# Adaptive feed-forward kernel with a ternary weight: the weight's preparation regrouped, and one tile of the projection moved behind the last third passes

### Which function is being tuned?

```python
q_emb = relu(cond @ W3 + b3)                       # 16 batches, 512 features
v_sum = sum(x, axis=1, keepdims=True)              # x: 16 x 256 x 512, n = 256
h = relu(((n * x + v_sum) * q_emb[:, None, :]) @ W2 + b2)
x_q = where(h > 0.33, 0.5, where(h < -0.33, -0.5, 0.0))      # h >= 0: 0.5 or 0
w_q = where(weight > 0.2, 0.6, where(weight < -0.2, -0.6, 0.0))
out = x + einsum('bsd,od->bso', x_q, w_q + rram_variation)   # weights 512 x 512
```

### Which lines change?

The weight is loaded ahead of the variation. GpSimd no longer scales the variation by 1/0.6. VectorE makes the ternary weight in two operations a half (before: two that also added the variation), then adds the variation in a third; each transpose waits for both halves. The lower parts of batches 4 and 5 (4 operations each on GpSimd) become one VectorE operation each. The projection's scale changes accordingly. In the last block, tile 3 of the projection of block 6 and its `finish` come behind the third passes.

```diff
+            for q in range(QUADS):
+                sp.dma_start(w_in[q * BLK:(q + 1) * BLK], weight_split[q]).then_inc(s_w, DMA)
             for q in range(QUADS):
                 sp.dma_start(r_in[q * BLK:(q + 1) * BLK], rram_split[q]).then_inc(s_r, DMA)
-            for q in range(QUADS):
-                sp.dma_start(w_in[q * BLK:(q + 1) * BLK], weight_split[q]).then_inc(s_w, DMA)
...
-            sp.wait_ge(s_ternary, 2)
+            sp.wait_ge(s_wsum, 2)
             load_res(1)
...
-            pool.wait_ge(s_r, QUADS * DMA)
-            for r in range(0, OB, OB // 4):
-                nc.gpsimd.tensor_scalar(r_in[:, r:r + OB // 4], r_in[:, r:r + OB // 4], 1.0 / SC_W, None, ALU.mult
-                                        ).then_inc(s_r_over, 1)
...
-            split(4)
-            split(5)
...
+            def rest(n):
+                s, cols = slot_of(n)
+                dve.wait_ge(s_cut, n - FIRST + 1)
+                nc.vector.tensor_tensor(x_lo[:, s, :, cols], xT[:, s, :, cols], x_cut[:, n % 2],
+                                        ALU.subtract).then_inc(s_x_lo, KD)
...
-            def add_ternary(h):
+            def compare_weight(h):
                 rows = slice(h * OB // 2, (h + 1) * OB // 2)
                 dve.wait_ge(s_w, QUADS * DMA)
-                dve.wait_ge(s_r_over, 2 * (h + 1))
-                nc.vector.scalar_tensor_tensor(r_in[:, rows], w_in[:, rows], TH_W, r_in[:, rows],
-                                               ALU.is_gt, ALU.add).then_inc(s_upper, 1)
-                dve.wait_ge(s_upper, h + 1)
-                nc.vector.scalar_tensor_tensor(r_in[:, rows], w_in[:, rows], -TH_W, r_in[:, rows],
-                                               ALU.is_lt, ALU.subtract).then_inc(s_ternary, 1)
+                nc.vector.tensor_scalar(w_below[:, rows], w_in[:, rows], -TH_W, None, ALU.is_lt).then_inc(s_below, 1)
+                dve.wait_ge(s_below, h + 1)
+                nc.vector.scalar_tensor_tensor(w_in[:, rows], w_in[:, rows], TH_W, w_below[:, rows],
+                                               ALU.is_gt, ALU.subtract).then_inc(s_ternary, 1)
+
+            def sum_weight(h):
+                rows = slice(h * OB // 2, (h + 1) * OB // 2)
+                dve.wait_ge(s_r, QUADS * DMA)
+                dve.wait_ge(s_ternary, h + 1)
+                nc.vector.scalar_tensor_tensor(r_in[:, rows], w_in[:, rows], SC_W, r_in[:, rows],
+                                               ALU.mult, ALU.add).then_inc(s_wsum, 1)
...
             def transpose_weight(h):
-                dve.wait_ge(s_ternary, h + 1)
+                dve.wait_ge(s_wsum, 2)
...
             cut(4)
-            add_ternary(0)
+            compare_weight(0)
             cut(5)
-            add_ternary(1)
+            rest(4)
+            rest(5)
+            sum_weight(0)
+            compare_weight(1)
+            sum_weight(1)
             transpose_weight(0)
...
                 finish(b - 1, 2)
-                finish(b - 1, 3)
+                if b < BLOCKS - 1:
+                    finish(b - 1, 3)
                 for m in range(KD - 1):
                     hidden(b, m)
             hidden(BLOCKS - 1, 3)
+            finish(BLOCKS - 2, 3)
...
-                for c in range(TILES):
+                for c in range(TILES - 1):
                     project(b - 1, c, out_ps[c], every).then_inc(s_out_ps, 1)
+                if b < BLOCKS - 1:
+                    project(b - 1, TILES - 1, out_ps[TILES - 1], every).then_inc(s_out_ps, 1)
                 for m in range(KD):
                     third_pass(b, m)
+            project(BLOCKS - 2, TILES - 1, out_ps[TILES - 1], every).then_inc(s_out_ps, 1)
```

More of the change, by code:

```diff
@@ L120, in adaln_ffn_kernel @@
         r_in = blocks_view(slice(TILES, 2 * TILES))
+        w_below = wT[:].rearrange("p j n -> p (j n)").rearrange("p (n f) -> p n f", f=FQ)
         w2_cut = x_cut[:].rearrange("p h k n -> p (h k n)").rearrange("p (k m c) -> p k m c", k=KD, m=KD)
@@ L184, in adaln_ffn_kernel @@
         s_out = sem("out_tile_ready")
-        s_r_over = sem("rram_over_weight_scale")
-        s_upper = sem("weight_above_added")
-        s_ternary = sem("weight_below_less_sum")
+        s_below = sem("weight_below_compared")
+        s_ternary = sem("weight_ternary_ready")
+        s_wsum = sem("weight_summed")
         s_wT = sem("weight_transposed")
@@ L513, in finish @@
                 dve.wait_ge(s_out_ps, TILES * b + c + 1)
-                nc.vector.scalar_tensor_tensor(tile, out_ps[c][:], -SC_X * SC_W, tile, ALU.mult, ALU.add).then_inc(s_out, 1)
-            def add_ternary(h):
+                nc.vector.scalar_tensor_tensor(tile, out_ps[c][:], SC_X, tile, ALU.mult, ALU.add).then_inc(s_out, 1)
+            def compare_weight(h):
                 rows = slice(h * OB // 2, (h + 1) * OB // 2)
                 dve.wait_ge(s_w, QUADS * DMA)
-                dve.wait_ge(s_r_over, 2 * (h + 1))
-                nc.vector.scalar_tensor_tensor(r_in[:, rows], w_in[:, rows], TH_W, r_in[:, rows],
-                                               ALU.is_gt, ALU.add).then_inc(s_upper, 1)
-                dve.wait_ge(s_upper, h + 1)
-                nc.vector.scalar_tensor_tensor(r_in[:, rows], w_in[:, rows], -TH_W, r_in[:, rows],
-                                               ALU.is_lt, ALU.subtract).then_inc(s_ternary, 1)
+                nc.vector.tensor_scalar(w_below[:, rows], w_in[:, rows], -TH_W, None, ALU.is_lt).then_inc(s_below, 1)
[8 more added lines that the diff above has]
+                                               ALU.mult, ALU.add).then_inc(s_wsum, 1)
             def transpose_weight(h):
                 rows = slice(h * OB // 2, (h + 1) * OB // 2)
-                dve.wait_ge(s_ternary, h + 1)
+                dve.wait_ge(s_wsum, 2)
                 nc.vector.transpose(wT[:, :, COLS[h]].rearrange("p j (n t) -> p n j t", t=BLK),
@@ L610, in _ @@
                 nc.vector.scalar_tensor_tensor(tile, out_ps[TILES - 1][:, cols] if h == 0 else hid_ps[0][:, cols],
-                                               -SC_X * SC_W, tile, ALU.mult, ALU.add).then_inc(s_out, 1)
+                                               SC_X, tile, ALU.mult, ALU.add).then_inc(s_out, 1)
         @block.tensor
```

### What did one profiled run look like?

One profiled execution on the slowest core, in us unless ns is written; L12 is line 12 of the kernel. 1 busy time (PEld: TensorE's weight loads), 2 busy tenths in 40 slices (PEclk: granted clock), 3 DMA queues, 4 the chain that ended last, 5 costly groups with the idle time before them and its releaser, 6 DMA issues.

```text
span 169.7 us, 2209 instructions
## 1 busy us (share of the span) xinstructions
PE 161.6 (95%) x704; PEld 133.8 (79%) x704; DVE 119.9 (71%) x151; ACT 96.5 (57%) x220; POOL 59.7 (35%) x74
## 2 busy tenths in 40 slices
PE   7989999997599999999999999999999999999793
PEld 2888997775489888888888888888888888888583
DVE  3589989899977899974699358944891567035432
ACT  2154699959938996398906983398619700500000
POOL 3000029999994097061504260155106230000000
DMA  5999999999970659704990199205800391014023
GB/s 169 240 251 241 256 214 218 227 226 237 320 256 0 244 167 291 291 0 130 252 363 2 65 234 370 77 4 157 337 2 0 134 298 66 0 62 167 23 111 137
DMA packets 31340, 29.01 MB, mean 171 GB/s; under 512 B 1728, under 2 KB 22496, under 8 KB 31328
## 3 DMA queue, kind: packets, MB, share of 16 engines
q1 hardware_dynamic: 30256, 28.07, 60.9%
q10 hardware_dynamic: 1008, 0.79, 1.5%
q0 software_dynamic: 64, 0.00, 0.0%
HBM read 20.47 MB, written 8.39 MB: 170 GB/s over the span
## 4 chain that ended last, share of the span: by engine, by line
PE 71%; POOL 12%; DVE 10%; issue 1%; DVEq 0%
PE out_ps L666 34%; PE hid_ps L641 13%; PE hid_ps L649 13%; PE hid_ps L635 11%; POOL x_lo L293 5%; POOL w_lo L278 4%; POOL x_res L283 4%; DVE xT L424 3%; DVE x_sum L439 2%; DVE x_cut L464 1%; DVE coef L441 1%; DVE x_sum L477 1%; DVE xT L454 1%; PE hid_ps L666 1%; DVE q_emb L435 0%
## 5 line engine op out<-in xcount | busy, mean ns | idle before, releaser
L293 POOL TENSOR_TENSOR x_lo<-xT,x_cut 128x256 fp32r<-128x256 f32 x48 | 38.0, 826 | 54.7 <-DVE x_cut L491 54.7
L666 PE MATMUL out_ps<-wT_lo,hid 128*128 128x512 f32 (+1 forms) x144 | 50.8, 363 | 0.9 <-issue 0.9
L666 PE MATMUL out_ps<-wT_hi,hid 128*128 128x512 f32 (+1 forms) x144 | 50.7, 363 | 0.0
L514 DVE SCALAR_TENSOR_TENSOR x_res<-out_ps,x_res 128x512 f32<-128x512 f32 x31 | 21.3, 689 | 35.3 <-PE out_ps L666 35.3
L321 ACT ACTIVATE xT<-xT,coef,q_scale 128x256 f32<-128x256 f32 x64 | 33.5, 594 | 6.1 <-DVE coef L441 5.9
L666 PEld LDWEIGHTS out_ps<-wT_lo,hid 128*128 128x128 f32 x144 | 27.2, 189 | 5.5 <-issue 1.3
L424 DVE STREAM_TRANSPOSE xT<-x_in 128x1024 f32<-128x1024 f32 x15 | 30.5, 2041 | 0.7 <-PE hid_ps L679 0.7
L666 PEld LDWEIGHTS out_ps<-wT_hi,hid 128*128 128x128 f32 x144 | 27.2, 189 | 4.3
L349 ACT ACTIVATE hid_ps<-hid_ps 128x512 f32<-128x512 f32 x24 | 13.4, 571 | 28.9 <-PE hid_ps L641 28.9
L328 ACT ACTIVATE junk<-xT,q_emb 128x256 bf16<-128x256 f32 x44 | 21.8, 496 | 6.2 <-DVE xT L424 6.2
L641 PE MATMUL hid_ps<-x_lo,w_lo 128*128 128x512 f32 x96 | 22.9, 390 | 1.7 <-POOL x_lo L293 1.7
(11 more groups left out here) (51 smaller groups left out, 129.2 us busy)
## 6 DMA issues: line engine op xcount, KB each, us to landing
x_res<-in_x SPq DMA_DIRECT2D x8, 1024.0 KB, 6.7
out<-x_res SPq DMA_DIRECT2D x31, 256.0 KB, 2.2
x_in<-in_x SPq DMA_DIRECT2D x20, 256.0 KB, 5.0
x_in<-in_x SPq DMA_DIRECT2D x20, 128.0 KB, 5.1
w_sb<-in_L_cond_W SPq DMA_DIRECT2D x5, 256.0 KB, 5.9
x_res<-in_L_ffn_rram_variation SPq DMA_DIRECT2D x4, 256.0 KB, 5.8
x_res<-in_L_ffn_weight SPq DMA_DIRECT2D x4, 256.0 KB, 6.8
w_sb<-in_L_cond_W ACTq DMA_DIRECT2D x1, 256.0 KB, 2.8
```

Source lines behind the costliest of these rows:

```text
L293: nc.gpsimd.tensor_tensor(x_lo[:, s, k, cols], xT[:, s, k, cols], x_cut[:, n % 2, k], ALU.subtract).then_inc(s_x_lo, 1)
L514: nc.vector.scalar_tensor_tensor(tile, out_ps[c][:], -SC_X * SC_W, tile, ALU.mult, ALU.add).then_inc(s_out, 1)
L666: mm = nc.tensor.matmul(bank[:, cols], hid[:, b % 2, k, c * P:(c + 1) * P], w[:, k, cols], start=(k == 0 and w is wT_lo), stop=(k == KD - ...
```

### How fast was the old version?

| what | us |
|---|---|
| median of 3 runs (lowest to highest) | 172.37 (172.34 to 173.12) |
| the profiled execution: time, span | 171.52, 169.7 |
| PE busy, all of the span | 161.6 (95%) |
| DVE busy, ACT busy, POOL busy | 119.9, 96.5, 59.7 |
| PE's last direct matmul of block 1 ends | 38.73 |
| `x_cut` of batch 6 on DVE, at 58.97, POOL idle | 0.69 |
| `x_df` of batch 4 on DVE, at 57.62, POOL idle | 1.22 |
| `w2_lo` scaled on ACT, all four, ends | 41.70 |

### What was predicted before the run?

From 39 us TensorE was taken as the limit, pausing only for three waits. Later projection +1.0, late VectorE and ScalarE +0.4, filled end wait -0.9 made +0.5 us: 172.9 us, range 171.2 to 174.9.

### Did it help?

The edit cost 0.82% of the run time.

The changed kernel is slower: 173.74 us median (172.46 to 176.74, 22 runs) beside 172.31 us (171.52 to 174.31, 22 runs) of the kernel before on the same chips. The ratio is 1.0082, 95% interval 1.0060 to 1.0103, or 1.4 us. The profiled executions are 173.58 us (span 171.8) and 171.52 us (span 169.7). The mean granted clock of TensorE was between 0.969 and 0.990 in each of the 22 runs of the changed kernel.

What follows compares the result with a forecast made beforehand.

Steps and rivals of the forecast that it cites:

- The waits of TensorE in front of the lower passes go: Block 2: the 1.7 and 0.9 us waits before its lower and upper passes go; lower passes end near 46, not 49.2.
- What is won there turns into a wait for the weight of about 4 us: Before the projection: the 2.6 us won become a wait, as VectorE has the first `wT_lo` at 50.1 instead of 47.0.
- the two levels of price: VectorE's chain to the first `wT_lo`: ends at 51.9 at busy prices, 48.5 with GpSimd idle; 50.1 taken.
- the sum: Whole kernel: +1.0 for the later projection, +0.4 for VectorE and ScalarE, -0.9 for the end, which is +0.5 us.
- The clock stays at 1.00: TensorE around the projection: clock 1.00 so far, a fall priced at nothing and named only for a wait of almost 6 us.
- the slow-side sentence: Before the projection: VectorE at busy prices throughout, `wT_lo` at 51.9, wait almost 6 us, clock may fall, kernel 174.8 us.
- VectorE and ScalarE come out late, for 0.4 us: Before the hidden chunks of block 2: both engines come out 2 us later, with slack of about 1 us, priced at 0.4.
- The end gives 0.9 us: Last block: a tile of eight matmuls fills the 0.9 us wait behind the last third pass, about -0.9 us, same tail.

Runs made afterwards that it cites:

- the weight's part with the wait filled: The changed kernel with the last block in its old order and 15 matmuls on zeroed data in TensorE's wait before the projection: 173.98 us median, ratio 1.0070.

### Why was the prediction right in range and direction, and off in its sum?

The main cause of the slowdown is TensorE's clock. The changed kernel leaves TensorE 3.8 us without work in front of the projection; the granted clock falls from 1.00 to 0.50 (2.4 to 1.2 GHz), and the next 27 matmuls start 0.21 us apart instead of 0.12, which costs 2.64 us. With 15 matmuls on zeroed data put into that wait, and the weight no earlier, the clock stayed at 1.00 and the ratio to the kernel before went from 1.0082 (1.0060 to 1.0103) to 1.0014 (0.9984 to 1.0044): about 1.2 us by the medians, 1.7 by the spans, 2.1 in the traces from the projection's start to the lower passes of block 3. All 26 runs of the changed kernel had a mean clock of 0.969 to 0.990, all 20 with the wait filled, with either end, 0.998 to 1.000. The Trainium skill, TensorE: Matmul & The Clock Gate, section Part 1, gives the same two levels, the lower as that of an engine that was idle; the trace agrees (0.50 behind the 3.8 us wait, 1.00 with it filled).

What the change brings apart from the clock nearly cancels: the weight's part with the wait filled took 1.0070 times the time before, the reordered end alone 0.9923, together 0.999, and the changed kernel with the wait filled 1.0014.

The prediction said 172.9 us (171.2 to 174.9), half a microsecond slower, and gave "slower by over 0.5%" a chance of 0.38, no more than "within 0.5%"; measured were 173.74 beside 172.31. Step by step:

- **The waits of TensorE in front of the lower passes go: right.** `x_lo` was ready at 38.4, and the lower passes began at 42.09 instead of 45.31.
- **What is won there turns into a wait for the weight of about 4 us: right.** It was 3.8 us. VectorE had the first lower part of the weight at 49.60, forecast 50.1, by the two levels of price that it named: 0.69 and 1.22 us with GpSimd idle, 1.2 and 1.6 to 1.8 beside it. The projection started 0.59 us later than before, where the sum had 0.9 to 1.0.
- **The clock stays at 1.00: this step failed.** The sum put nothing for it, though it forecast a wait of about 4 us. The fall stood in the slow-side sentence only, tied to a wait of almost 6 us, and without a price: a start 2.8 us later, +0.4 and -0.9 on 172.4 already give 174.7 of the 174.8 us stated there. A wait of 3.8 us was enough. The missing term is +2.64 us in the trace.
- **VectorE and ScalarE come out late, for 0.4 us: right in mechanism, but it is not in the measured time.** At half clock TensorE itself was so late that they caught up. With the clock kept at 1.00 the lateness showed, as 0.57 us between the projection and block 3.
- **The end gives 0.9 us: mis-sized.** Alone it made the kernel 0.9923 (0.9899 to 0.9948) times as long, 1.3 us less, and it gave 1.17 us in the trace of that kernel and in that of the changed one: the 0.9 us wait and a slower start of the matmuls behind it.

The terms that the traces show are +0.59, +2.64 and -1.17, which is +2.06, the difference of the two profiled spans (171.8 and 169.7). That the result stayed near the forecast is in part luck: the start was 0.3 to 0.4 us less late than forecast, the 0.4 us for VectorE and ScalarE did not show and the end gave 0.27 more, which took back about 1 of the 2.64 us that the sum lacked.

Over many runs the difference is smaller, 1.4 us, and the changed kernel's runs spread more (172.46 to 176.74 beside 171.52 to 174.31). The profiled one, with a mean clock of 0.979, is one of 12 at 0.969 to 0.980; the other 10 had 0.988 to 0.990, which is, as an estimate, half as long at the low clock. Four further runs had a ratio of 1.0137 (1.0076 to 1.0197). The kernel before is not free of such falls either: 10 of the 38 runs of it that the experiments were compared with had a mean clock of 0.98 to 0.99, and no trace shows where.

What made the wait so long is the load on VectorE. With the lower parts of batches 4 and 5 back on GpSimd, no wait in the trace was over 2.2 us and its clock stayed at 1.00, and the kernel took 0.9944 (0.9909 to 0.9980) times the time before. Over all runs that is no better than the reordered end alone, 0.9923 (0.9899 to 0.9948). In six of the ten the mean clock was 0.98 or 0.99, at 171.09 to 173.81 us, in the other four 1.00, at 170.25 to 170.91; whether this version gains once its clock holds was not tried. The weight's part as changed, without the reordered end, cost 1.0219 (1.0128 to 1.0310), and 1.0070 (1.0027 to 1.0112) with the wait filled.

Open: two of six profiled executions with the weight's part, and neither of the two without it, had a small VectorE operation held up for about 2.5 us. In these two the projection started 2.72 and 3.03 us later than in the kernel before, where 0.59 had been measured without the hold-up, and the half clock cost 2.21 and 1.98 us, so there the late start cost more than the clock. Whether that is chance or a trait of the change, and how much of the wider spread and of the 1.0219 it makes, eight traces don't tell.

### What carries over to other kernels?

When a change moves TensorE's waits together, price the longest one twice: the time waited, and the matmuls behind it at half clock. In the traces here three waits of 1.7, 0.9 and 0.9 us left the clock at 1.00 and one of 3.8 us cost 2.64 us more than itself. Look at the clock of every run, not of the profiled one alone. Before work moves to the engine that prepares TensorE's next operand, add up that engine's chain to the operand; an idle engine elsewhere is worth little if the chain through the busy one ends later.

### What did the runs show of the hardware?

- **Work on GpSimd slows VectorE and is slowed by it.** A scalar_tensor_tensor on 128x1024 took 1.22 us with GpSimd idle and 1.63 beside it, a tensor_scalar 0.69 and 1.18, in the same place of two kernels; GpSimd's eight subtractions took 10.8 us beside that stream, and 8.1 in the kernel before, where VectorE spent the last 3.45 us of them on transposes, at the same load of the DMA engines (1.07 and 1.06). The Trainium skill, GPSIMD Engine Reference, section Specifications, says that GpSimd shares its SBUF interfaces with VectorE and names VectorE's two-port modes and its instructions with two SBUF inputs as what contends with it; the trace agrees for the scalar_tensor_tensor, which reads two tiles of SBUF. In which mode the tensor_scalar ran it does not show.
- **A tiny VectorE operation was held up for 2.5 us and ended together with GpSimd's row of eight operations.** A product of 128x4 elements, 0.16 us elsewhere, took 2.61 and 2.53 us in two of the executions and ended within 0.03 us of GpSimd's eighth subtraction. In the other six the same operation took 0.16 to 0.58 us. That GpSimd is what held it is read from the ends that coincide; it was not tried.
